# Ranking the last batch beside the shared tiles, row loads queued ahead of stores, and norms on VectorE in a fused graph and mixture-of-experts kernel

## The chip, the cores and the metric

One core of one Trainium2 chip runs the whole program in one launch. The metric is the device time in microseconds (us). The engines are called as the profile calls them: PE is TensorE (matmuls), PEld its weight loads, DVE VectorE, ACT ScalarE, POOL GpSimd, SP SyncE, which here only issues DMAs.

## What is computed

`x` holds 64 graphs of 128 nodes with 128 features, and `adj` their adjacency. Four residual blocks follow each other:

```
x = x + relu(attention(LN(x), adj))                     # graph attention, softmax over neighbours
x = x + shared(LN(x)) + routed(LN(x))                   # see below
x = x + GRU(attention(LN(x), adj), LN(x))               # graph attention, then a GRU cell
x = x + relu(W2[e] . relu(W1[e] . LN(x) + b1[e]) + b2[e])   # e = argmax of 32 router logits, hidden size 32

shared(v) = gelu(v @ W1s + b1s) @ W2s + b2s              # hidden size 512
routed(v) = sum over the top 2 of 8 experts of weight * (gelu(v @ W1p[e] + b1p[e]) @ W2p[e] + b2p[e])
```

All is float32. The kernel makes exact enough products of float32 data by splitting each operand into a high part (type `fp32r`) and a low part and multiplying three times: high with high, low with high, high with low.

## The kernel before

The features stay on chip in `X` (node by feature) and `XNT` (the second norm, transposed). The work is cut into 16 groups of four graphs, 512 nodes each (`GT`, `G`), and runs in three stages, each a function with its own instruction streams for the five engines and a barrier of all engines at its end.

**First stage, `phase_a`.** The first attention block, the second block's norm, its router, and the ranking of its routed rows. The order of the steps on each engine comes from a table, `A_ORDER`: for each step and group a number, and `in_turn` issues every engine's steps by rising number. Every node picks two experts. So that an expert's rows stand together, each of the 16384 picks needs its row in a sorted list of 39 tiles of 512 rows. This is worked out for batches of groups (`BATCH`, before: 2, 2, 4, 4, 4 groups): DVE finds the two largest logits (`top`, `eq`, `key`, `index`, `hot`, L627 to L673), PE counts equal picks with a triangular and an all-ones matrix (`rank`, L883 to L895), and DVE turns the counts into rows (`move_base`, `place` and their followers, L678 to L727). POOL then writes each 128 rows of `rows` to their places in `sorted_rows` in memory by an indirect DMA (`R.scatter`, L346), 128 of them in all. `SOON` of them (60) are issued in the first stage, placed among POOL's other steps, the rest in the second stage. POOL also takes the power -0.5 of each norm's variance (`rstd`, L497). SP loads `x`, `adj` and the expert weights, stores the split weights to `expert_rows`, and clears `sorted_rows` in parts that belong to the batches (`cleared`).

**Second stage, `experts`.** First 16 shared tiles (one group each, weights on chip), then 39 routed tiles (512 sorted rows each, with the weights of the tile's own expert). It is written in plain loops. A tile has four chunks of 128 hidden features. PE transposes rows (`turn_rows`, L1033, routed tiles only), then alternates `up_chunk` of tile n with `down_chunk` of tile n-1 (L1024 to L1026, product by product), and transposes the finished tile n-2 (`turn_y`). ACT rounds rows, applies gelu (L1091, with biases `b1s`, `b1`), and copies finished tiles out. DVE makes the high part (L1150) and the low parts of the hidden values (`r_h_l`, L1158) and rows (`r_x_l`, L1144). After tile 2 DVE works out which expert owns which routed tile (`owners`, which signals `placed`) and in tiles 3 to 7 each tile's biases (`tile_biases`). POOL issues the scatters that are left, waits for `placed`, issues the first three weight fetches (`r_w`, L1003), the last 16 scatters, waits until all have landed (`sorted_out`), and from then on issues one fetch for each tile when the buffer comes free (three buffers). SP issues the four bias loads (L986, ACT waits for them at L1113), then after `sorted_out` the row loads (`r_rows`, L983, three buffers) and the stores of finished rows (L994):

```
for j in range(NP):
    if j + NX < NP:
        load_rows(j + NX)          # waits for x_ps: tile j's rows have been transposed
    sp.wait_ge(y_done, j + 1)      # tile j is finished
    sp.dma_start(stored(R.routed)[j], flat(y[j % NY])).then_inc(y_stored[j % NY], 16)
```

**Third stage, `phase_c`.** POOL gathers the two routed rows of each node (L1316), DVE adds them to `X` (L1352), and the third and fourth block follow, by a table `C_ORDER`, again with 16 groups. It holds two norms for each group. A norm is: DVE's statistics and variance (L1364 to L1398), POOL's power (L1330), DVE's `shift` = -mean * rstd (L1409), and ACT's `c_xn` = rstd * X + shift, four instructions (L1574). PE transposes it (L1696) and goes on to project. The fourth block multiplies every node with the hidden layers of all 32 experts, in eight chunks of four experts (`up0` to `down7`, L1701 to L1703), and keeps the chosen one by a mask.

## Time and profile before

| | |
|---|---|
| median of 3 runs | 1052.25 us (1052.21 to 1060.5) |
| the profiled execution | 1053.44 us |
| its span in the trace | 1051.7 us |
| mean granted PE clock | 0.928 of full speed |
| PE | 890.2 us busy (85% of the span), 4559 matmul groups |
| PEld | 721.6 us (69%) |
| DVE | 780.7 us (74%), 2177 instructions |
| ACT | 663.5 us (63%), 1454 |
| POOL | 386.0 us (37%), 377 |

The busy shares are means over three stages that differ, so the view by stage below has to be read beside them. The row that ends a wait names the engine and the data that released it: `[0.41 <-DMA r_rows<-sorted_rows]` says that the engine sat idle for 0.41 us and went on when a DMA into `r_rows` had landed. The prefixes `a_`, `r_` and `c_` of names are the three stages.

### The profile page before, as it was taken

To read this page: it belongs to the slowest core of one execution; us is meant where nothing else is said; L and a number is where in the kernel's file an instruction comes from. 1 tells how busy PE (TensorE), PEld (TensorE's weight loads), DVE (VectorE), ACT (ScalarE), POOL (GpSimd) and SP (SyncE) were. 2 spreads that over 40 slices of the span, in tenths; PEclk is the share of its full clock that TensorE was granted. 3 is DMA by queue.
4 is the path that set the end of the run, shared out by engine and by line. 5 is a ranking of instruction groups with operands and counts; after the bars stand their busy time and mean duration, and the time that the engine had idled before them with its cause. 6 is when DMAs were issued, how large, how long until landed. Compare 5 with 4: busy or idle time off the path is not lost. (4 is left out here: it accounts for less than half of the span.)

```text
span 1051.7 us, 15097 instructions
## 1 busy us (share of the span) xinstructions
PE 890.2 (85%) x4559; PEld 721.6 (69%) x4559; DVE 780.7 (74%) x2177; ACT 663.5 (63%) x1454; POOL 386.0 (37%) x377
## 2 busy tenths in 40 slices
PE   4787783899798999999998047899999999999997
PEld 3666672677586777777776035778888877777775
DVE  7788984899676777777775356898888888767663
ACT  3876882667556666666666146767777767766542
POOL 2257786787601111111110665766344521000000
PEclk9988985889899999999999557899999999999999
DMA  7768242112416666666663521212111100000000
GB/s 263 277 215 289 77 159 94 45 43 79 152 59 214 218 235 214 218 234 219 214 228 137 141 75 51 53 46 69 41 41 44 51 19 11 11 11 11 21 11 21
DMA packets 68753, 121.16 MB, mean 115 GB/s; under 512 B 9536, under 2 KB 42880, under 8 KB 63680
## 3 DMA queue, kind: packets, MB, share of 16 engines
q1 hardware_dynamic: 54096, 61.12, 17.3%
q0 software_dynamic: 13808, 57.69, 16.7%
q10 hardware_dynamic: 768, 1.38, 0.5%
q8 instruction: 37, 0.61, 0.3%
q14 instruction: 44, 0.36, 0.1%
HBM read 78.74 MB, written 41.42 MB: 114 GB/s over the span
## 5 line engine op out<-in xcount | busy, mean ns | idle before, releaser
L1158 DVE TENSOR_TENSOR r_h_l<-r_hidden,r_h_h 128x512 fp32r<-128x512 f32 x220 | 152.0, 693 | 12.2 <-ACT r_h_h L1097 5.2
L1316 POOL DMA_INDIRECT c_pick<-routed_rows,slot x128 | 129.5, 1012 | 71.0 <-DVE X L1352 35.5
L346 POOL DMA_INDIRECT sorted_rows<-rows,index x128 | 141.6, 1106 | 37.0 <-issue 36.8
L1091 ACT ACTIVATE r_hidden<-r_ps_h,r_bias 128x512 f32<-128x512 f32 x156 | 107.6, 689 | 60.6 <-PE r_ps_h L1026 54.7
L1661 ACT ACTIVATE c_hidden_h<-c_ps_u 128x512 fp32r<-128x512 f32 x128 | 75.9, 595 | 89.5 <-PE c_ps_d L1703 49.5
L1003 POOL DMA_INDIRECT r_w<-expert_rows,r_fetch x39 | 40.5, 1037 | 239.9 <-PE r_ps_y L1026 239.0
L1528 DVE SCALAR_TENSOR_TENSOR c_hidden_l<-c_ps_u,c_hidden_h 128x512 fp32r<-128x512 f32 x128 | 88.0, 688 | 54.3 <-ACT c_hidden_h L1661 53.8
L1150 DVE CAST r_h_h<-r_hidden 128x512 fp32r<-128x512 f32 x204 | 88.5, 434 | 46.5 <-ACT r_hidden L1091 44.8
L1330 POOL TENSOR_TENSOR c_rstd<-c_var,nhalf 128x4 f32<-128x4 f32 x32 | 33.8, 1059 | 197.4 <-DVE c_var L1398 197.1
L1024 PE MATMUL r_ps_h<-r_x_h,r_w 128*128 128x512 f32 x156 | 67.5, 433 | 0.0
L1091 ACT ACTIVATE r_hidden<-r_ps_h,r_b1s 128x512 f32<-128x512 f32 x64 | 43.9, 689 | 35.0 <-PE r_ps_h L1026 31.1
L1024 PE MATMUL r_ps_y<-r_h_h,r_w 128*128 128x512 f32 x156 | 61.3, 393 | 0.0
L1574 ACT ACTIVATE c_xn<-X,c_shift,c_rstd 128x128 f32<-128x128 f32 x128 | 52.6, 485 | 13.5 <-DVE c_shift L1409 13.5
L1026 PE MATMUL r_ps_h<-r_x_h,r_w 128*128 128x512 f32 x156 | 61.2, 392 | 0.0
L1026 PE MATMUL r_ps_y<-r_h_h,r_w 128*128 128x512 f32 x156 | 61.0, 391 | 0.0
L1025 PE MATMUL r_ps_h<-r_x_l,r_w 128*128 128x512 f32 x156 | 60.9, 390 | 0.0
L1025 PE MATMUL r_ps_y<-r_h_l,r_w 128*128 128x512 f32 x156 | 60.8, 390 | 0.0
L497 POOL TENSOR_TENSOR a_rstd<-a_var,nhalf 128x4 f32<-128x4 f32 x32 | 35.5, 1123 | 56.5 <-DVE a_var L573 56.3
L1701 PE MATMUL c_ps_u<-c_xnt_h,c_w_h 128*128 128x512 f32 x128 | 54.5, 426 | 0.2 <-ACT c_hot_t L1654 0.2
L1701 PE MATMUL c_ps_d<-c_hidden_h,c_w_h 128*128 128x512 f32 x128 | 53.2, 415 | 0.7 <-DVE c_hidden_l L1528 0.7
L1785 PE MATMUL c_ps_u<-c_hot_t,c_row_b 128*128 128x512 f32 x128 | 50.6, 395 | 0.0
L1702 PE MATMUL c_ps_d<-c_hidden_l,c_w_h 128*128 128x512 f32 x128 | 50.6, 395 | 0.0
(296 smaller groups left out, 2529.4 us busy)
## 6 DMA issues: line engine op xcount, KB each, us to landing
sorted_rows<-a_no_rows SPq DMA_DIRECT2D x16, 624.0 KB, 5.6
r_rows<-sorted_rows SPq DMA_DIRECT2D x39, 256.0 KB, 3.5
routed_rows<-r_y SPq DMA_DIRECT2D x39, 256.0 KB, 3.2
expert_rows<-a_parts SPq DMA_DIRECT2D x16, 512.0 KB, 4.6
a_x_new<-x SPq DMA_DIRECT2D x16, 256.0 KB, 3.3
a_adj<-adj SPq DMA_DIRECT2D x16, 256.0 KB, 4.8
a_raw<-L_ffn_Wp SPq DMA_DIRECT2D x16, 256.0 KB, 4.6
c_adj<-adj SPq DMA_DIRECT2D x16, 256.0 KB, 3.0
```

Source lines behind the costliest of these rows:

```text
L346: pool.indirect_dma_start(self.sorted, bass.IndirectOffsetOnAxis(ap=self.index[:, k, b:b + 1], axis=0), self.rows[:, b, :], None).then_inc ...
L1024: nc.tensor.matmul(dst, a[0], b[0], start=first, stop=False)
L1025: nc.tensor.matmul(dst, a[0], b[1], start=False, stop=False)
L1026: return nc.tensor.matmul(dst, a[1], b[0], start=False, stop=last)
L1091: nc.scalar.activation(hidden[k % NH][:], ps_h[k % NH][:], ACT.Gelu, bias=by).then_inc(gelu_done, 1)
L1150: nc.vector.tensor_copy(h_h[FC * (n % 2) + c][:], hidden[(FC * n + c) % NH][:]).then_inc(h_high, 1)
L1158: nc.vector.tensor_tensor(h_l[k][:], hidden[(FC * n + c) % NH][:], h_h[k][:].bitcast(F32), ALU.subtract).then_inc(h_low, 1)
L1316: pool.indirect_dma_start(pick[g % 2][:, n, :], None, R.routed, bass.IndirectOffsetOnAxis(ap=R.slot[:, GT * g + t, n % K0:n % K0 + 1], axis=0)
L1528: nc.vector.scalar_tensor_tensor(low[:], ps_u[k % 2][:], 0.0, high[:].bitcast(F32), ALU.max, ALU.subtract).then_inc(S["hidden_low"], 1)
L1574: last = nc.scalar.activation(to[g % 2][:, t, :], X[:, GT * g + t, :], ACT.Identity, bias=shift[g % 3][:, t:t + 1], scale=rstd[g % 3][:, t ...
L1661: nc.scalar.activation(hidden_p[k % 2][0][:], ps_u[k % 2][:], ACT.Relu).then_inc(S["hidden_high"], 1)
L1701: nc.tensor.matmul(dst, a[0], b[0][:], start=first, stop=False)
```

## The change

Five things are changed.

1. **The last batch.** `BATCH` becomes (2, 2, 4, 5, 3), and the last batch (groups 13 to 15) is not ranked in the first stage any more. Its logits stay in PSUM (`R.ps_l`, which is now shared by the stages and lends the second stage its `ps_x`), and DVE ranks it in the second stage in 28 steps (`rank_last`), one behind each chunk of shared tiles 0 to 2 and 4 to 7. PE counts at the head of shared tile 4. POOL waits for step 28 ahead of the last batch's scatters. `owners` moves from behind tile 2 to behind tile 8, and the biases from tiles 3 to 7 to tiles 9 to 13.
2. **Scatters in the first stage.** `SOON` becomes 62, and `A_ORDER` is a new table.
3. **Biases.** The four bias loads are issued by SP in the first stage, behind the setup loads; SP waits for them at the stage's end, and for the clearing of the last batch's part, for which POOL waited before.
4. **Row loads.** SP issues the load of routed tile j+3 ahead of the store of tile j-2; it stood ahead of the store of tile j.
5. **Norms of the third stage.** `shift` is gone; DVE makes `xn` itself by subtracting the mean and multiplying by rstd, in four instructions, in place of ACT. `C_ORDER` is a new table.

The core of the diff:

```diff
-BATCH = (2, 2, 4, 4, 4)
+BATCH = (2, 2, 4, 5, 3)
-SOON = 60
+LAST = NQ - 1
+SOON = 62
...
-    "shift1": "2845 3502 4324 4937 5985 7003 7618 8698 9342 10312 11498 11912 13058 13363 14470 14794",
+    "shift1": "2844 3273 4213 5295 6197 6595 8027 8391 9355 10216 11304 11794 12724 13626 14671 15034",
...
-    "shift": "1995 3445 4404 6255 7960 10431 11799 13169 15406 16973 19289 20142 22909 24446 26855 28563",
-    "xn": "2019 3469 4540 6288 8254 10983 11868 13808 16141 17172 19313 21183 23553 26077 28316 30960",
+    "xn": "1995 3188 4685 6482 7407 10272 11761 14071 16421 18495 20867 23220 24028 26864 29155 30732",
...
+        self.b1s, self.b2s, self.b1, self.b2 = sb("b1s", [P, FC]), sb("b2s", [P, 1]), sb("b1", [P, E0, FC]), sb("b2", [P, E0])
+        self.ps_l = [ctx.enter_context(nc.psum_tensor(f"ps_l{n}", [P, 512], F32)) for n in range(2)]
...
+    def count(self, nc, hots, q):
+
+        size = GT * BATCH[q]
+        nc.tensor.matmul(self.ranks(q), self.earlier[:], hots[:, 0:size + 1, :], start=True, stop=False, skip_group_check=True)
+        for t in range(size):
+            last = nc.tensor.matmul(self.ranks(q)[:, t + 1:size + 1, :], self.ones[:], hots[:, t:t + 1, :].to_broadcast([P, size - t, E0]),
+                                    start=False, stop=(t == size - 1), skip_group_check=True)
+        return last
...
+            for dst, src in ((R.b1s, "L0_ffn_b1s"), (R.b2s, "L0_ffn_b2s"), (R.b1, "L0_ffn_b1p"), (R.b2, "L0_ffn_b2p")):
+                sp.dma_start(dst[:], W[src]).then_inc(b_in, 16)
...
             for k in range(2):
                 sp.wait_ge(w_out[k], 16 * E0)
+            sp.wait_ge(b_in, 64)
+            sp.wait_ge(cleared[LAST], 16 * len(clears(LAST)))
...
-            for dst, src in ((b1s, "L0_ffn_b1s"), (b2s, "L0_ffn_b2s"), (b1, "L0_ffn_b1p"), (b2, "L0_ffn_b2p")):
-                sp.dma_start(dst[:], W[src]).then_inc(b_in, 16)
             sp.wait_ge(sorted_out, 1)
             for j in range(NX):
                 load_rows(j)
-            for j in range(NP):
+            def store_rows(j):
+                finished(sp, y_done, j)
+                sp.dma_start(stored(R.routed)[j], flat(y[j % NY])).then_inc(y_stored[j % NY], 16)
+
+            for j in range(NP + 2):
                 if j + NX < NP:
                     load_rows(j + NX)
-                sp.wait_ge(y_done, j + 1)
-                sp.dma_start(stored(R.routed)[j], flat(y[j % NY])).then_inc(y_stored[j % NY], 16)
+                if j >= 2:
+                    store_rows(j - 2)
...
-            for n in range(SOON, K0 * B - 16):
+            for n in range(SOON, K0 * R.first(LAST)):
+                R.scatter(pool, n)
+            pool.wait_ge(ranked, RANK_STEPS)
+            for n in range(K0 * R.first(LAST), K0 * B - 16):
                 R.scatter(pool, n)
             pool.wait_ge(placed, 1)
...
             for n in range(NT + 2):
+                if n == 4:
+                    pe.wait_ge(ranked, 12)
+                    R.count(nc, hots, LAST).then_inc(counted_ps, 1)
...
             round_rows(0)
-            act.wait_ge(b_in, 64)
...
+            def rank_last(k):
...
+                if k:
+                    dve.wait_ge(ranked, k)
+                if k in (0, 6):
+                    last = nc.vector.tensor_reduce(top, found, AXX, ALU.max)
+                elif k in (1, 7):
+                    last = nc.vector.tensor_tensor(equal, found, wide(top), ALU.is_equal)
...
+                elif k == 12:
+                    dve.wait_ge(counted_ps, 1)
...
+                last.then_inc(ranked, 1)
...
+                    if n < 3:
+                        rank_last(FC * n + c)
+                    elif 4 <= n < 8:
+                        rank_last(FC * (n - 1) + c)
                     if c == 0 and 2 <= n < G + 2:
                         add_y(n - 2)
-                if n == 2:
+                if n == 8:
                     owners()
-                    dve.wait_ge(b_in, 64)
-                if 3 <= n < 4 + FC:
-                    tile_biases(n - 3)
+                if 9 <= n < 10 + FC:
+                    tile_biases(n - 9)
...
-            def shift(n):
-                _, _, mom, _, rstd, shift = moments_of[n]
+            def normal(n):
+                _, _, mom, _, rstd = moments_of[n]
+                to, turned = (xn1, "hot_ps") if n else (xn, "xnt_ps")
 
                 def step(g):
                     finished(dve, S["rstd" + n], g)
-                    vacated(dve, S["xn" + n], g, 3)
-                    nc.vector.scalar_tensor_tensor(shift[g % 3][:], mom[g % 3][:, 0], -1.0, rstd[g % 3][:], ALU.mult,
-                                                   ALU.mult).then_inc(S["shift" + n], 1)
+                    vacated(dve, S[turned], g, 2)
+                    for t in range(GT):
+                        last = nc.vector.tensor_scalar(to[g % 2][:, t, :], X[:, GT * g + t, :], mom[g % 3][:, 0, t:t + 1],
+                                                       rstd[g % 3][:, t:t + 1], ALU.subtract, ALU.mult)
+                    last.then_inc(S["xn" + n], 1)
...
-                    for t in range(GT):
-                        last = nc.scalar.activation(to[g % 2][:, t, :], X[:, GT * g + t, :], ACT.Identity, bias=shift[g % 3][:, t:t + 1],
-                                                    scale=rstd[g % 3][:, t:t + 1])
-                    last.then_inc(S["xn" + n], 1)
```

What stands on the engines where the stages meet and in the loops is shown by four pieces of their programs, in program order; `x9` is nine alike in a row.

POOL around the border of the first and the second stage, before (`a_rstd` is a norm's power, the DMAs into `sorted_rows` are the scatters, those into `r_w` the weight fetches):

```order
L497 TENSOR_TENSOR a_rstd<-a_var,nhalf 128x4
L346 DMA sorted_rows<-rows,index 19968x128 x9
...
L346 DMA sorted_rows<-rows,index 19968x128 x52
L1003 DMA r_w<-expert_rows,r_fetch 128x2048 x3
L346 DMA sorted_rows<-rows,index 19968x128 x16
L1003 DMA r_w<-expert_rows,r_fetch 128x2048 x36
```

The same place of POOL's program after the change:

```order
L517 TENSOR_TENSOR a_rstd<-a_var,nhalf 128x4
L373 DMA sorted_rows<-rows,index 19968x128 x7
...
L373 DMA sorted_rows<-rows,index 19968x128 x50
L1025 DMA r_w<-expert_rows,r_fetch 128x2048 x3
L373 DMA sorted_rows<-rows,index 19968x128 x16
L1025 DMA r_w<-expert_rows,r_fetch 128x2048 x36
```

Seven scatters stand behind the first stage's last rstd, where nine stood, and 50 + 16 in the second stage, where 52 + 16 stood.

SP at the start of the second stage, before (in brackets what each waits for; `r_y` is the finished tile):

```order
L986 DMA r_b1s<-L_ffn_b1s 128x4
L986 DMA r_b2s<-L_ffn_b2s 128x1
L986 DMA r_b<-L_ffn_b1p 128x32
L986 DMA r_b<-L_ffn_b2p 128x8
L983 DMA r_rows<-sorted_rows 128x512 [waits r_sorted_out]
L983 DMA r_rows<-sorted_rows 128x512 x2
L983 DMA r_rows<-sorted_rows 128x512 [waits r_x_ps]
L994 DMA routed_rows<-r_y 128x512 [waits r_y]
L983 DMA r_rows<-sorted_rows 128x512 [waits r_x_ps]
L994 DMA routed_rows<-r_y 128x512 [waits r_y]
```

The same place of SP's program after the change:

```order
L1003 DMA r_rows<-sorted_rows 128x512 [waits r_sorted_out]
L1003 DMA r_rows<-sorted_rows 128x512 x2
L1003 DMA r_rows<-sorted_rows 128x512 [waits r_x_ps] x3
L1010 DMA routed_rows<-r_y 128x512 [waits r_y]
L1003 DMA r_rows<-sorted_rows 128x512 [waits r_x_ps]
L1010 DMA routed_rows<-r_y 128x512 [waits r_y]
```

The bias loads have left the stage, and three loads stand ahead of the first store where one stood, so every later load stands two stores further ahead.

DVE in the third stage, the first group's norm, before (`c_var` is the variance, `c_xnt_h` and `c_xnt_l` the parts of the transposed norm):

```order
L1387 SCALAR_TENSOR_TENSOR c_mom<-c_half,c_stats 128x4
L1388 SCALAR_TENSOR_TENSOR c_mom<-c_half 128x4
L1398 SCALAR_TENSOR_TENSOR c_var<-c_half,c_mom 128x4
L1409 SCALAR_TENSOR_TENSOR c_shift<-c_mom,c_rstd 128x4
L1418 CAST c_xnt_h<-c_xnt 128x512
L1423 TENSOR_TENSOR c_xnt_l<-c_xnt,c_xnt_h 128x512
```

The same norm on DVE after the change:

```order
L1491 SCALAR_TENSOR_TENSOR c_mom<-c_half,c_stats 128x4
L1492 SCALAR_TENSOR_TENSOR c_mom<-c_half 128x4
L1502 SCALAR_TENSOR_TENSOR c_var<-c_half,c_mom 128x4
L1515 TENSOR_SCALAR c_xn<-X,c_mom,c_rstd 128x128 x4
L1525 CAST c_xnt_h<-c_xnt 128x512
L1530 TENSOR_TENSOR c_xnt_l<-c_xnt,c_xnt_h 128x512
```

Four 128x128 instructions stand on DVE in place of one of 128x4; the rest of the norm is as it was.

## Rows read from the trace of the kernel before

**Rows 1.** By stage, core 0: from:to, length, busy us (instructions) per engine, clock, DMA.

```profile
core 0: us, PE busy (x) PEld busy (x) DVE busy (x) ACT busy (x) POOL busy (x), PEclk, DMA share, GB/s
0.00:169.00 169.00, 123.15 (x814) 104.18 (x814) 133.52 (x621) 120.06 (x355) 96.92 (x99) 0.88 0.62 211
169.00:180.70 11.70, 1.22 (x17) 1.13 (x17) 7.84 (x33) 0.00 (x0) 4.51 (x5) 0.50 0.10 32
180.70:280.70 100.00, 94.68 (x400) 73.43 (x400) 86.26 (x153) 65.56 (x104) 78.80 (x71) 0.92 0.22 75
296.60:559.30 262.70, 243.32 (x1187) 193.17 (x1186) 192.25 (x338) 169.87 (x260) 36.67 (x36) 1.00 0.60 210
610.40:675.00 64.60, 47.92 (x189) 38.77 (x189) 44.26 (x154) 38.75 (x110) 44.22 (x45) 0.68 0.21 56
675.00:900.00 225.00, 216.16 (x1142) 178.93 (x1143) 192.54 (x599) 162.00 (x399) 98.00 (x95) 1.00 0.15 40
```

**Rows 2.** Timeline at the first border: start, duration, instruction, idle before and releaser.

```profile
168.96 0.29 DVE L627 TENSOR_REDUCE top<-a_ps_l 128x16 f32<-128x128 f32 x1 [5.26 <-PE a_ps_l L883]
...
178.90 0.18 DVE L727 CAST index<-rank 128x32 uint32<-128x32 f32 x1
...
184.85 0.62 ACT L1080 CAST r_x_h<-XNT 128x512 fp32r<-128x512 f32 x1 [3.51 <-DMA r_b<-L_ffn_b2p]
```

**Rows 3.** Timeline of POOL at the first border.

```profile
173.77 0.96 POOL L346 DMA_INDIRECT sorted_rows<-rows,index  x1 [0.31 <-issue]
180.73 0.16 POOL L1006 IOTA r_tile_i<- 128x39 int32 x1 [6.00 <-POOLq L267]
```

**Rows 4.** The scatters of L346 from 180 to 290 us.

```profile
L346 POOL DMA_INDIRECT sorted_rows<-rows,index x68: 957/1073/2327, 181.4 to 282.7; - x68
```

**Rows 5.** Timeline where the first routed rows are loaded and transposed.

```profile
285.00 4.16 SPq L983 DMA_DIRECT2D r_rows<-sorted_rows  x4
...
287.70 1.12 PE L1033 MATMUL r_ps_x<-ident,r_rows 128*128 128x128 f32 x4 [6.86 <-DMA r_rows<-sorted_rows]
```

**Rows 6.** Timeline of one routed tile, 401.6 to 409.8 us.

```profile
401.67 0.39 PE L1025 MATMUL r_ps_y<-r_h_l,r_w 128*128 128x512 f32 x1
...
401.90 0.39 PE L1026 MATMUL r_ps_y<-r_h_h,r_w 128*128 128x512 f32 x1
...
402.56 1.04 POOL L1003 DMA_INDIRECT r_w<-expert_rows,r_fetch  x1 [6.45 <-PE r_ps_y L1026]
...
402.70 0.66 PE L1033 MATMUL r_ps_x<-ident,r_rows 128*128 128x128 f32 x4 [0.41 <-DMA r_rows<-sorted_rows]
...
405.83 0.32 SPq L994 DMA_DIRECT2D routed_rows<-r_y  x1
...
406.19 0.43 SPq L983 DMA_DIRECT2D r_rows<-sorted_rows  x1
...
409.70 0.66 PE L1033 MATMUL r_ps_x<-ident,r_rows 128*128 128x128 f32 x4 [0.41 <-DMA r_rows<-sorted_rows]
```

**Rows 7.** The row transposes, L1033 on PE: duration ns min/median/max, first and last start.

```profile
L1033 PE MATMUL r_ps_x<-ident,r_rows x156: 270/273/477, 287.7 to 559.4; 128*128 128x128 f32 x156
```

**Rows 8.** The row loads, L983 on SP: from issue to landing.

```profile
DMA to landing us min/median/max: 2.6/3.5/4.3
```

**Rows 9.** The weight fetches, L1003 on POOL, 300 to 560 us.

```profile
DMA to landing us min/median/max: 5.4/5.7/6.9
```

**Rows 10.** Timeline of DVE in a shared tile.

```profile
275.45 0.69 DVE L1158 TENSOR_TENSOR r_h_l<-r_hidden,r_h_h 128x512 fp32r<-128x512 f32 x1 [0.54 <-ACT r_h_h L1097]
276.55 0.69 DVE L1144 TENSOR_TENSOR r_x_l<-XNT,r_x_h 128x512 fp32r<-128x512 f32 x1 [0.40 <-ACT r_x_h L1080]
```

**Rows 11.** Timeline of DVE in the first stage: a norm.

```profile
14.10 1.11 DVE L583 TENSOR_SCALAR a_xn<-a_x_new,a_mom,a_rstd 128x128 f32<-128x128 f32 x4
```

**Rows 12.** Timeline in the third stage: the same norm step there.

```profile
608.47 0.16 DVE L1409 SCALAR_TENSOR_TENSOR c_shift<-c_mom,c_rstd 128x4 f32<-128x4 f32 x1 [1.17 <-POOL c_rstd L1330]
...
608.66 1.65 ACT L1574 ACTIVATE c_xn<-X,c_shift,c_rstd 128x128 f32<-128x128 f32 x4 [10.25 <-DVE c_shift L1409]
```

**Rows 13.** The norms of L1574 on ACT, 675 to 900 us.

```profile
L1574 ACT ACTIVATE c_xn<-X,c_shift,c_rstd x84: 477/483/515, 679.5 to 896.7; 128x128 f32<-128x128 f32 x84
```

163 lines of the change are left out of this document (109 added, 54 removed), and 377 rows, old and new, of tables (A_ORDER, C_ORDER).

## The prediction

> **What bounds the kernel now.** I read the windows by stage first [rows 1]. They show three stages (the third runs to the end). The first (0 to 180.7 us) has no single bound: PE, DVE and ACT are busy 73, 79 and 71% of 169 us, and then come 11.7 us in which PE works 1.2, ACT nothing and DVE 7.8. The second is bound by PE in its tiles, with a hole of 7.0 us at 280.7. In the third, PE is busy 96% from 675 to 900, after a ramp in which it is at 74% and a mean clock of 0.68.
>
> The timeline at the first border explains the 11.7 us [rows 2]: the last logits are done, and DVE ranks the last four groups in a chain from 168.96 to 179.08; every step waits for the one before, nothing runs beside it but POOL's row scatters, and at 180.73 all engines start the second stage. There ACT waits another 3.51 us for the four bias loads.
>
> The hole at 280.7 is POOL's [rows 3 to 5]. POOL leaves the first stage after its 60th scatter at 174.7, waits for the border, and issues 68 scatters and three weight fetches from 181.4 to 283.7, 1.44 us each. Only then do rows load (285.00), and PE transposes the first at 287.70 though it was free at 280.8.
>
> In the routed tiles, the wait before the row transposes is the one to look at [rows 6]: products follow each other at 0.23 us, so the transposes could start at 402.13; they start at 402.70, because the row load was queued on SP behind the store of a finished tile (405.83, then 406.19) and landed just late. The period shown is 7.00 us, 0.57 of it wait. The last transposes start at 559.4 (fourth of their group, so the group at 559.05); the 37 periods from 296.6 take 262.45 us, 7.09 each [rows 1, 7].
>
> **The change part by part, against the profiled execution of 1053.44 us** (span 1051.7; it lies 1.2 above the median of 1052.25).
>
> *The last ranking.* The chain of 10.1 us leaves the border. Its end is no longer DVE's but POOL's. In POOL's order two scatters more (62) stand in the first stage, seven behind the last rstd where nine stood, so behind a last rstd at the same time POOL would be done two issues of 1.27 us [rows 3] sooner, at 172.2 instead of 174.73. Against it stand 55 scatters instead of 51 ahead of that rstd (5.1 us if nothing hides them, though the first of them comes two rstds earlier in the order), a ranking of five groups rather than four, and four bias loads on SP ahead of the second group's rows (0.43 us each, 1.7). So POOL ends between 172.2 and 178.9; I take 175.3, and with the 1.65 us from DVE's end to the new stage [rows 2, 3] the stage starts at 177.0, not 180.7: **-3.7 us** (from +0 to -7).
>
> *The second stage up to its routed tiles.* POOL has 66 scatters instead of 68: 2 x 1.44 = **-2.9 us**, if it never waits. It now waits twice. After 42 scatters (60 us into the stage) it needs the ranking, which ends with shared tile 7; after 8 more (72 us) it needs `placed`, which follows tile 8. The 15 shared tiles before the hole take 100 us, the slow start, `owners` and the biases among them, 6.7 each: eight tiles are 53 us, nine 60, and with `owners` at their end some 65. Both waits end in time, by about 7 us. PE's wait for the last row is thus still POOL's: transposes at 177.0 + 107.0 - 2.9 = 281.1 instead of 287.7, together **-6.6 us**. The ranking's DVE work (7.8 us at 16 graphs, about 7 at 12) is spread over seven tiles, four steps or 1.0 us in each. A tile leaves DVE that much: it waits 0.54 us for ACT's rounded chunk and 0.40 before x_l [rows 10]. PE adds 13 small products where 17 stood at the border, inside its 1.2 us there [rows 1]. Should the cover fail, PE comes up to 3 us later to a wait of 4 us, so nothing is lost. The bias loads' 3.51 us goes the same way: gain for PE, none for POOL. It is counted at nothing; what is late next is POOL.
>
> POOL's own speed is a doubt. A scatter took 957 ns at the shortest, 1073 in the middle and 2327 at the longest beside DVE's work [rows 4], so DVE's small steps could stretch it: at most by their 7 us. By the Trainium skill (SBUF — State Buffer, Who interferes with whom) a DVE instruction in a two-port mode or with two SBUF inputs shuts GpSimd out until it ends; the spread of the scatter times in this trace agrees, and by that rule most of those 7 us would be added.
>
> *Row loads ahead of stores.* SP now issues load j+3 ahead of store j-2, on the transposes of tile j+1, two tiles before its use. The load lands in 3.5 us, 4.3 at most [rows 8], of 13: the wait goes. What is late next? The weights. A fetch starts 0.66 us after the start of the last product of the tile that frees its buffer (402.56 against 401.90 in rows 6) and lands 5.4 to 6.9 us later, 5.7 in the middle [rows 9]: ready at 6.4, against a need at about 7.0 when the period is 6.43. So 7.00 - 0.57 = 6.43 is open to PE; some fetches of 6.9 will stick out, and I take 6.5: 262.45 - 37 x 6.5 = **-22 us** (from -24.5 at 6.43 down to -5 at 6.95).
>
> *The last stage's norms on DVE.* Removed from ACT: 32 steps of four at 0.48 us; removed from DVE: 32 shifts of 0.15. Added to DVE: 32 steps of four TENSOR_SCALAR 128x128, at the 1.11 us that four of the same operation take in the first stage [rows 11 to 13]. One norm is then 1.1 us instead of 0.19 + 1.65, 0.75 sooner. The chain of waits runs through five of ACT's norms between 608 and 705 us, one of which is shown, so the ramp gains 5 x 0.75 = 3.7. From 675 to 900 lie 21 norms (84 instructions of ACT). PE is busy 96% there, and DVE would rise from 192.5 of 225 us (86%) by 1.0 us a norm, 20 us, to 94%. The new order relieves this: DVE's last add of picked rows comes after 76 of the 128 expert chunks, not 64, so the front work thins out. I take **-3.5 us** (from -8, a ramp that also regains its clock sooner, to +8, half a microsecond of PE wait in each of 16 groups).
>
> **Sum:** -6.6 - 22 - 3.5 = -32.1: 1021.3 profiled, 1020 to 1021 on the scale of the median. I say 1021. About 1% can be told from no change here.
>
> **The rivals.**
> *The weights become the wait.* The rows' load now starts with the fetch instead of 3.6 us after it. If this stretches landing to its longest shown, 6.9 us, the period is about 6.95 and this part gives 5 us: 1038. For it: the fetch has only 0.6 us to spare. Against: the longest landing was met with a load and a store beside it, and DMA is at 60% in that window. The Trainium skill (DMA: Bandwidth & Descriptors, Issuing engines are not separate DMA queues) has all queues interleave on the same 16 DMA engines; no row here shows load and fetch started together.
> *DVE or POOL eats the border and the last stage.* Scatters stretched by 7 us, or DVE at 94% holding back PE by 0.5 us a group (+8 instead of -3.5): 1028 to 1033.
> *The load gains nothing.* If the row wait is something other than the queue behind the store, 22 us stay away: 1043, no change. Against: the load follows the store by 0.36 us, and 406.19 + 3.5 is 409.69, where the next transposes start (409.70).
> *Slower, by the last stage.* DVE, nearly full, works in order, and each of PE's down products needs one of its results. If DVE sets the pace and PE's holes bring its clock towards the lower level (1.2 GHz), as in the ramp (0.68 on average), every group grows. The gains of 28.6 us ahead of it are used up at 1.8 us a group; at 3 us a group in 16 groups the time is 1053.4 - 28.6 + 48 = 1073. For it: DVE's 86% before anything is added. Against: ACT gets two norms or 3.3 us a group lighter, so its results come sooner, and from 900 on DVE has less to do.
>
> **How the numbers follow.** My forecast (1011 to 1030) 0.66; weights 0.12; DVE or POOL 0.12; nothing from the loads 0.05; slower by the last stage 0.03; a first stage much later or another mishap near the old time 0.02. Range: 1011, the low ends of two terms together, to 1037, which takes in the second case and most of the first; some 0.15 lie outside. Faster by over 1% (below 1041.7): 0.91; within 1%: 0.06; slower: 0.03.
>
> **What would show it.** The second stage's first instruction at 175 to 179, behind a POOL scatter and not behind DVE; the first row transposes near 281 with PE still waiting; a period of 6.4 to 6.6 with no wait on the row load, and any left on r_w; in the last stage the ramp over by about 3 us sooner measured from the stage's start, DVE above 90% up to 900, and PE at 96% still. I am wrong if the period stays near 7, if PE waits for DVE's hidden_l or X in each group, or if the first stage ends later than 180.7.

## The result

The changed kernel takes 999.4 us (median of 4 runs, 994.18 to 1001.9) against 1056.38 us for the kernel before beside it: ratio 0.9448, interval 0.9401 to 0.9496, so 57 us faster by the medians and 53 to 63 by the interval. The forecast was 1021 us, with 1011 to 1037 as its range: the direction is right, the size is not, and the time lies below the range. The profiled execution took 994.18 us with a span of 992.4 us, 59.3 less than the 1051.7 before.

The windows by stage of the kernel after come first; the columns are those of [rows 1], and the cuts are at the same events.

```profile
0.00:168.00 168.00, 127.45 (x818) 107.41 (x818) 134.07 (x620) 119.38 (x355) 98.34 (x103) 0.86 0.62 214
168.00:177.45 9.45, 0.07 (x1) 0.00 (x0) 0.00 (x0) 0.00 (x0) 2.68 (x3) 0.50 0.08 28
177.45:276.60 99.15, 90.39 (x414) 70.75 (x414) 91.26 (x186) 66.90 (x106) 73.96 (x71) 0.98 0.24 81
283.00:524.30 241.30, 238.96 (x1192) 196.99 (x1191) 192.05 (x339) 165.61 (x260) 36.40 (x35) 1.00 0.66 229
575.10:632.70 57.60, 41.57 (x176) 34.31 (x176) 43.41 (x154) 28.78 (x80) 40.56 (x41) 0.71 0.20 55
632.70:857.70 225.00, 225.00 (x1205) 189.21 (x1202) 217.10 (x680) 143.49 (x349) 105.36 (x98) 1.00 0.15 43
```

The border still has 9 us in which nothing runs but POOL. The routed tiles are now 99% PE. The last row is the surprise: from 632.7 to 857.7 PE is busy in all of 225 us, where it was 96% before, although DVE has risen from 86% to 96%.

To see where the 59 us come from, both spans are cut at six events: the second stage's first instruction, the first and the last row transposes, PE's first transposes of a third-stage norm, and the first and the last expert product (`c_ps_u`). All starts are read from the instruction views.

| part | before | after | moved | forecast |
|---|---|---|---|---|
| first stage and border | 180.7 | 177.5 | -3.2 | -3.7 |
| second stage to the first row transposes | 107.0 | 99.1 | -7.9 | -2.9 |
| first to last row transposes | 271.7 | 248.1 | -23.6 | -22 |
| on to PE's first third-stage transposes | 51.1 | 50.4 | -0.7 | 0 |
| from there to the first expert product (ramp) | 61.3 | 57.6 | -3.7 | -3.7 |
| first to last expert product (steady part) | 370.8 | 350.7 | -20.1 | about 0 |
| tail | 9.1 | 9.0 | -0.1 | 0 |

One part carries most of the miss: 20 us in the steady part of the last stage. The first, second and fifth row vary between executions of the same code by about as much as they moved here; means over several executions stand below.

**The border.** These are rows of the timeline at the first border of the kernel after.

```profile
166.69 0.69 DVE L752 TENSOR_TENSOR w2s_l<-a_raw,w2s_h 128x512 fp32r<-128x512 f32 x1 [1.28 <-ACT w2s_h L847]
...
170.33 0.96 POOL L373 DMA_INDIRECT sorted_rows<-rows,index  x1 [0.30 <-issue]
...
177.46 0.16 POOL L1028 IOTA r_tile_i<- 128x39 int32 x1 [6.17 <-POOLq L268]
```

DVE is done at 167.4 and POOL at 171.29, yet the next stage starts only 6.17 us later. Before, that distance was 6.00 us ([rows 3]: 174.73 to 180.73), and DVE's chain ended 1.65 us ahead of the start. Which of the two opened the new stage is seen in the other executions with the first stage of before: in experiments 2, 4, 9, 10 and 11 the stage starts 6.00 to 6.03 us behind POOL's last scatter, and 1.07 to 1.65 us behind DVE's end (experiment 5, with 6.47 and 2.12, fits neither). POOL's distance is the steady one, so POOL's end set this border already, and taking DVE's chain away alone should have given next to nothing, though no run tried it alone; the gain is POOL's earlier end.

**The first routed rows and a routed tile.** The timeline of the kernel after where [rows 5] was read, and then one tile as in [rows 6].

```profile
273.92 3.65 SPq L1003 DMA_DIRECT2D r_rows<-sorted_rows  x4
...
276.57 0.66 PE L1058 MATMUL ps_l<-ident,r_rows 128*128 128x128 f32 x4 [2.85 <-DMA r_rows<-sorted_rows]
```

```profile
400.11 0.60 PE L1058 MATMUL ps_l<-ident,r_rows 128*128 128x128 f32 x4
...
400.54 1.04 POOL L1025 DMA_INDIRECT r_w<-expert_rows,r_fetch  x1 [5.37 <-PE r_ps_y L1051]
...
403.18 0.32 SPq L1010 DMA_DIRECT2D routed_rows<-r_y  x1
...
403.54 0.43 SPq L1003 DMA_DIRECT2D r_rows<-sorted_rows  x1
...
406.50 0.60 PE L1058 MATMUL ps_l<-ident,r_rows 128*128 128x128 f32 x4
```

The period shown is 6.39 us, and no wait stands before the transposes. The 37 periods from 284.65 to 524.38 us take 239.73 us, 6.48 each, where they took 7.09. The store is still issued just ahead of a load (403.18, 403.54); the load now serves the tile after the next but one, and not the next. It is issued 3.00 us behind the weight fetch (400.54), where it was 3.63 behind it.

In two of the 37 periods PE stops at the first product of a tile, which needs that tile's weights:

```profile
420.46 0.47 PE L1049 MATMUL r_ps_h<-r_x_h,r_w 128*128 128x512 f32 x1 [0.58 <-issue]
...
518.34 0.47 PE L1049 MATMUL r_ps_h<-r_x_h,r_w 128*128 128x512 f32 x1 [1.69 <-DVE r_x_l L1171]
```

The weight fetch issued at 413.33 took 7.0 us to land, that of 510.09 took 8.2: they landed at 420.33 and 518.29, and PE went on 0.13 and 0.05 us later. The profile does not name the fetch ("issue" is a wait for nothing that it shows, and L1171 makes the low part of the next tile's rows), but these are waits for weights, 2.3 us in all.

**The wait that was there.** The view of waits of the kernel before, from 675 to 1040 us, names what engine and line waited, for whom, us in total, times, and the longest. This is its first row for PE.

```profile
PE c_ps_d L1795 <- DVE X L1536: 14.9, 14, 1.7
```

L1795 is the first product of a group into `c_ps_d` (in `down0`); `X` L1536 is DVE's add of the finished group, which reads that bank. One such place in the timeline of the kernel before:

```profile
746.28 0.60 PE L1696 MATMUL c_ps_d<-ident,c_y 128*128 128x128 f32 x4
...
746.91 0.69 DVE L1536 TENSOR_TENSOR X<-X,c_ps_d 128x512 f32<-128x512 f32 x1 [0.45 <-PE c_ps_d L1696]
...
747.75 0.47 PE L1795 MATMUL c_ps_d<-c_hot_t,c_row_b 128*128 128x512 f32 x1 [0.87 <-DVE X L1536]
```

And the same three instructions of one group after:

```profile
748.69 0.60 PE L1789 MATMUL c_ps_d<-ident,c_y 128*128 128x128 f32 x4
...
750.28 0.68 DVE L1643 TENSOR_TENSOR X<-X,c_ps_d 128x512 f32<-128x512 f32 x1
...
752.38 0.39 PE L1888 MATMUL c_ps_d<-c_hot_t,c_row_b 128*128 128x512 f32 x1
```

Before, the bank is rewritten 1.47 us after the transposes and nothing stands between them, so PE stands still for DVE's add. After, it is rewritten 3.69 us later, behind 14 other products, and no wait is left. The new table moved `turn_y` of a finished group away from the next `down0`. Its numbers say so: for the fourth group 17290 against 17334 for the `down0` behind it before, 16644 against 17086 after.

How much of the 20.1 us this accounts for is read from the whole steady part. The windows of the kernel before, of experiment 2 below (in which only this wait is attacked) and of the kernel after:

```profile
671.80:1042.60 370.80, 353.12 (x1840) 290.11 (x1839) 288.43 (x822) 247.75 (x598) 105.32 (x103) 1.00 0.11 30
```

```profile
667.70:1025.80 358.10, 350.93 (x1842) 290.05 (x1841) 288.22 (x823) 247.60 (x600) 106.80 (x104) 1.00 0.11 31
```

```profile
632.70:983.40 350.70, 349.19 (x1843) 290.72 (x1841) 310.74 (x908) 210.10 (x494) 111.40 (x104) 1.00 0.11 32
```

PE is idle for 17.7 us before (353.12 of 370.80 busy) and for 1.5 after; 16.2 of the 20.1 us are idle time, and 3.9 are PE's busy time, which is longer around stops.

### The profile page after: what moved, and what is told of

It is laid out like the page before. It is cut to its first block and busy times, and to the rows that moved or that the text cites. A ratio compares the mean times of both kernels' runs of the same rounds, so it can differ in the third digit from the quotient of the medians.

```text
span 992.4 us, 15050 instructions
## 1 busy us (share of the span) xinstructions
PE 875.1 (88%) x4559; PEld 721.0 (73%) x4559; DVE 801.4 (81%) x2272; ACT 611.9 (62%) x1326; POOL 382.4 (39%) x377
## 5 line engine op out<-in xcount | busy, mean ns | idle before, releaser
L1420 POOL DMA_INDIRECT c_pick<-routed_rows,slot x128 | 132.2, 1033 | 86.3 <-DVE X L1456 52.0
L373 POOL DMA_INDIRECT sorted_rows<-rows,index x128 | 133.3, 1041 | 40.4 <-issue 36.5
L1119 ACT ACTIVATE r_hidden<-r_ps_h,b1s 128x512 f32<-128x512 f32 x64 | 44.0, 689 | 34.4 <-PE r_ps_h L1051 25.4
L1795 PE MATMUL c_ps_d<-c_hidden_l,c_w_h 128*128 128x512 f32 x128 | 50.5, 395 | 0.0
L1796 PE MATMUL c_ps_d<-c_hidden_h,c_w_l 128*128 128x512 f32 x128 | 50.5, 394 | 0.0
```

The costliest lines, as they stand in the source:

```text
L373: pool.indirect_dma_start(self.sorted, bass.IndirectOffsetOnAxis(ap=self.index[:, k, b:b + 1], axis=0), self.rows[:, b, :], None).then_inc ...
L1119: nc.scalar.activation(hidden[k % NH][:], ps_h[k % NH][:], ACT.Gelu, bias=by).then_inc(gelu_done, 1)
L1420: pool.indirect_dma_start(pick[g % 2][:, n, :], None, R.routed, bass.IndirectOffsetOnAxis(ap=R.slot[:, GT * g + t, n % K0:n % K0 + 1], axis=0)
L1795: nc.tensor.matmul(dst, a[0], b[1][:], start=False, stop=False)
L1796: return nc.tensor.matmul(dst, a[1], b[0][:], start=False, stop=last)
```

## The experiments

Each kernel is timed against the kernel before on its own chip; before had medians of 1047.7 us (experiments 1 to 4), 1050.95 (5 to 8) and 1051.45 (9 to 12). The parts are cut as above; the profiled executions, all in us:

| kernel | start of 2nd stage | to first rows | routed | ramp | steady | span |
|---|---|---|---|---|---|---|
| before | 180.7 | 107.0 | 271.7 | 61.3 | 370.8 | 1051.7 |
| 2 `turn_y` early | 180.5 | 105.7 | 271.7 | 59.9 | 358.1 | 1035.8 |
| 4 loads ahead | 179.2 | 101.6 | 251.9 | 59.9 | 370.8 | 1023.5 |
| 5 norms on DVE | 181.9 | 107.9 | 271.5 | 60.9 | 381.2 | 1062.9 |
| 9 both of 2 and 4 | 179.8 | 104.4 | 252.6 | 56.3 | 358.1 | 1011.1 |
| 10 both of 2 and 5 | 186.4 | 108.3 | 275.8 | 59.1 | 359.7 | 1048.8 |
| 11 biases late | 180.2 | 106.3 | 273.4 | 58.5 | 371.0 | 1048.9 |
| after | 177.5 | 99.1 | 248.1 | 57.6 | 350.7 | 992.4 |
| 1 `turn_y` late | 174.9 | 97.3 | 250.6 | 53.6 | 366.4 | 1002.5 |
| 3 norms on ACT | 180.2 | 97.9 | 249.2 | 63.0 | 364.7 | 1015.4 |
| 6 stores first | 178.1 | 97.4 | 271.6 | 58.4 | 350.7 | 1015.2 |
| 7 fewer early scatters | 172.6 | 113.7 | 251.6 | 53.3 | 350.7 | 1001.3 |
| 8 biases back | 173.9 | 99.9 | 246.8 | 53.2 | 350.8 | 983.9 |
| 12 after again | 175.9 | 102.5 | 247.8 | 57.4 | 350.7 | 993.5 |

The steady part repeats to 0.2 us wherever its code is the same (370.8 to 371.0, 350.7 to 350.8, 358.1 twice). The first stage, the way to the first rows and the ramp differ by 5 to 7 us between executions of the same code (the first stage of before takes 179.2 to 186.4 us in seven of them); a few us there prove nothing.

**1. Only `turn_y` and its add back, in the kernel after.** New numbers for two rows of the table, in groups 1 to 13:

```diff
-    "turn_y": "9834 12265 14502 16644 19021 21493 ...
+    "turn_y": "9834 12472 14665 17042 19349 21633 ...
-    "add_experts": "10039 12409 14615 16882 19232 21570 ...
+    "add_experts": "10039 12557 14750 17127 19434 21718 ...
```

> The kernel after, with only PE's transposes of the finished experts' output (turn_y, into c_ps_d) and DVE's add of it moved back to where they stood before: right ahead of the next group's first write of c_ps_d, in groups 1 to 13. Theory A (the last stage lost 1.1 us a group to DVE's add between the transposes and that write, and the new order's six or more products between them hide it): 13 waits of 0.9 us idle come back on that write, 1.1 us each with the pipeline's refill, so +14 us on the kernel after (about 1013 where that is 999). Rival B (the 20 us came from a lighter ACT or another part of the new order): within 3 us of the kernel after, and PE's idle time before that write stays under 3 us in all.

Measured: 1004.45 us, ratio 0.9601 (0.9543 to 0.9659) against 0.9448 for the kernel after. The steady part went from 350.7 to 366.4, +15.7, and the waits of this kernel from 630 to 990 us have the row again:

```profile
PE c_ps_d L1888 <- DVE X L1643: 12.2, 13, 1.4
```

Theory A holds: 13 waits of 0.94 us. All of PE's waits in the steady part are 12.4 us more than in the kernel after (13.8 against 1.4), and PE's busy time is 3.3 us more (352.52 against 349.19), together 1.2 us for each stop.

**2. Only `turn_y` and its add moved ahead, in the kernel before.**

```diff
-    "turn_y": "9689 12517 14913 17290 19667 22046 ...
+    "turn_y": "9689 12222 14618 17132 19509 21888 ...
-    "add_experts": "9774 12677 15013 17401 19749 22170 ...
+    "add_experts": "9774 12322 14718 17232 19609 21988 ...
```

> The kernel before, with only turn_y and the add moved ahead, so that six or more products stand between the transposes and the next write of c_ps_d in groups 1 to 11. Theory A: -12 us (11 groups of 1.1 us), 1040 where before is 1052, the third stage shorter by that and everything else as it was. Rival B: within 3 us of before; a lower bound of A is -5 if ACT's output comes too late for the earlier transposes and PE waits there instead.

Measured: 1036.55 us, ratio 0.9881 (0.9834 to 0.9928). The steady part is 358.1, -12.7, and the wait is down to the three groups in which nothing was won:

```profile
PE c_ps_d L1795 <- DVE X L1536: 4.2, 3, 1.7
```

A move of two rows of numbers thus gives 1.2% by itself. Theory A is confirmed from the other side. What is left between this kernel's 358.1 and the 350.7 of the kernel after is in the windows above: 5.7 us of PE's idle time (7.2 against 1.5) and 1.7 us of busy time. Its waits have names too: the 4.2 us shown, and 1.6 us of PE waiting for ACT's `c_xn` (2 times). The new table has neither, so most of the 7.4 us are the same wait in the last groups.

**3. Norms on ACT again, with the new table.** The third stage's code is that of before (the shift on DVE, the norm on ACT), the table that of after, with the shift one number ahead of the norm:

```diff
+    "shift": "1994 3187 4684 6481 7406 10271 ...
     "xn": "1995 3188 4685 6482 7407 10272 ...
...
-                        last = nc.vector.tensor_scalar(to[g % 2][:, t, :], X[:, GT * g + t, :], mom[g % 3][:, 0, t:t + 1],
-                                                       rstd[g % 3][:, t:t + 1], ALU.subtract, ALU.mult)
+                        last = nc.scalar.activation(to[g % 2][:, t, :], X[:, GT * g + t, :], ACT.Identity, bias=shift[g % 3][:, t:t + 1],
+                                                    scale=rstd[g % 3][:, t:t + 1])
```

> The kernel after with its order table, but the third stage's norms made by ACT again (DVE makes the shift). Theory A (order, not engine): the ramp is 3.7 us longer, from 675 on at most 3 us more, so +4 to +7 us on the kernel after. Rival B (a lighter ACT gave the 20 us): +15 to +24 us, with PE waiting for ACT's hidden parts or probabilities in every group. Rival C (DVE was too full, norms on DVE cost time): up to 5 us faster than after.

Measured: 1014.42 us, ratio 0.9657 (0.9596 to 0.9717), some 2% above the kernel after. Steady part 364.7, +14.0, ramp 63.0, +5.4. Theory A's "at most 3 us" was wrong, and the size is rival B's (15 us by the medians, some 22 by the ratios). B's mechanism, a wait for ACT in every group, is not what is seen. From 645 to 1000 us PE waits for ACT in several places:

```profile
PE c_ps_m L1802 <- ACT c_hot_t L1760: 2.4, 3, 0.9
...
PE c_ps_m L1802 <- ACT c_xn L1680: 2.1, 4, 1.2
...
PE c_ps_f L1821 <- ACT c_xnt L1689: 1.6, 1, 1.6
```

The whole of PE's waits there is 8.7 us, against 1.4 in the kernel after. That is 7.3 us of the 14.0; most of the rest is PE's busy time, 354.82 us against 349.19 in the steady part. The new table places its steps for norms that are done on DVE. Whether a table made for norms on ACT would reach 350.7 us too was not tried.

**5. Norms on DVE, with the table of before.** The reverse pairing: before, with the norms of the kernel after at the numbers at which ACT made them.

> The kernel before with its own order table, but the third stage's norms made by DVE at the places where ACT made them (the shift is gone). Theory A: the ramp up to the first expert product 3 to 4 us shorter, the waits of PE for DVE's add (14.9 us) all still there, the steady part within 4 us of before: 1044 to 1050 where before is 1052. Rival B (the norms on DVE alone give the last stage's gain, whatever the order): -15 us or more, with the steady part from the first to the last expert product near 351 us instead of 371. Rival C (DVE at 94% holds PE back in an order not made for it): +5 us or more, with waits for r_hidden or c_hidden_l on PE.

Measured: 1062.15 us, ratio 1.013 (1.0067 to 1.0194): slower. The steady part is 381.2, +10.4, with this in the view of waits from 675 to 1050 us:

```profile
PE c_ps_d L1782 <- DVE X L1537: 19.7, 14, 2.3
```

Rival C's size holds (+5 us or more), but not the waits that it named, for the hidden parts: these are 2.0 us. A fuller DVE comes later to its add, and PE is waiting for just that: this row grew by 4.8 us, from 14.9, all of PE's waits by 6.0, from 17.7, and PE's busy time by 4.3. The ramp gained nothing (60.9).

**10. The same, with `turn_y` moved ahead as in 2.**

> The kernel before with its table, norms on DVE and turn_y moved ahead. Theory G (with PE's wait on DVE's add gone, a DVE that is up to 5 points fuller costs nothing, and the norms on DVE are worth a few us): steady part from the first to the last expert product 351 to 356 us, at or below the 358.1 of norms on ACT with turn_y ahead. Theory H (norms on DVE cost 10 us wherever the table was made for ACT's norms): steady part 364 to 369.

Measured: 1048.37 us, ratio 0.9956 (0.9891 to 1.0021). Steady part 359.7. The window says more than the time:

```profile
675.00:900.00 225.00, 221.28 (x1173) 183.52 (x1172) 212.52 (x676) 138.56 (x332) 105.93 (x101) 1.00 0.15 42
```

Of the 10.4 us that norms on DVE cost in the old table, 8.8 go when `turn_y` stands ahead. H is refuted. G is half right: DVE at 94% (212.52 of 225) costs only 1.6 us once PE does not wait for its add, but it gives nothing either. The last stage's cases side by side, steady part in us:

| | norms on ACT | norms on DVE |
|---|---|---|
| table of before | 370.8 | 381.2 |
| table of before, `turn_y` ahead | 358.1 | 359.7 |
| table of after, `turn_y` back | not run | 366.4 |
| table of after | 364.7 | 350.7 |

**4. Only the row loads ahead of the stores, in the kernel before.** The edit is that of the change's loop on SP.

> The kernel before with only SP's row loads issued ahead of the stores of two tiles earlier. Theory: period of a routed tile 7.09 to 6.40, PE no longer waits for r_rows, -23 us, all of it between the first row transposes and the last. Rival: part of it depended on the other edits (weights late in some tiles): -10 us or less, with PE or its weight loads waiting for r_w.

Measured: 1025.78 us, ratio 0.978 (0.9735 to 0.9825). Routed stage 251.9, -19.8; PE has no wait for `r_rows` behind the first tile. But it stops five times at the first product of a tile, 5.7 us in all, the longest named as a wait for DVE and the others as "issue". Four of the five end within 0.11 us of the landing of a weight fetch that took 6.8 to 8.8 us; for the fifth the trace has no landing. One of the four:

```profile
408.76 0.47 PE L1028 MATMUL r_ps_h<-r_x_h,r_w 128*128 128x512 f32 x1 [1.42 <-issue]
```

The fetch for it was issued at 400.80 and took 7.9 us: 408.70. So the weights did become the wait in a few tiles. This kernel gains 3.8 us less in the routed stage than the whole change, and it has 3.4 us more of such stops (5.7 against 2.3).

**6. The stores first again, in the kernel after.**

```diff
-            for j in range(NP + 2):
+            for j in range(NP):
                 if j + NX < NP:
                     load_rows(j + NX)
-                if j >= 2:
-                    store_rows(j - 2)
+                store_rows(j)
```

> The kernel after with the row load of tile j+3 queued behind the store of tile j-1 and ahead of that of tile j, as before. Theory: the period of a routed tile goes back from 6.40 to about 7.1, +24 us, with PE waiting for r_rows in every tile; nothing else moves. Rival: other edits of the change (a routed stage that starts earlier, rows in other buffers) hold part of the gain: +10 us or less.

Measured: 1014.63 us, ratio 0.9668 (0.96 to 0.9736). Routed stage 271.6, +23.5, and from 283 to 547 us:

```profile
PE ps_l L1057 <- DMA r_rows<-sorted_rows: 20.9, 29, 1.5
```

PE has none of the stops for weights here. The queue behind the store was the cause, in both directions.

**9. The two reorderings alone, 2 and 4 together.**

> The kernel before with only two reorderings: SP's row loads issued ahead of the stores, and turn_y with its add moved ahead in 11 groups. No operation is added, removed or given to another engine. Theory: they act in different stages and add up, 20 to 24 us in the routed stage and 12.7 us in the last: 1016 to 1019 where before is 1052, ratio 0.965 to 0.97, routed stage 248 to 252 us and steady part 358 us. Rival: they collide (the transfers of the one are paid again in the other): under 25 us in all.

Measured: 1015.92 us, ratio 0.9626 (0.9544 to 0.9709). Routed 252.6, steady 358.1: they add up, 19.1 and 12.7, 32 us of the 59, without one operation added or moved to another engine. (The whole is 3.7% or 39 us faster; the rest of it lies in the parts that vary.) What stays to the kernel after, 18.7 us between the profiled executions, is 2.3 in the first stage, 5.3 to the first rows, 4.5 in the routed tiles, 0.5 behind them and 7.4 in the steady part, with 1.3 in the ramp the other way. The parts of the change that act on the first two, the last ranking and the new first table, were not run alone.

**7. 54 scatters in the first stage instead of 62.**

```diff
-SOON = 62
+SOON = 54
...
-    "scatter22": "- - - - - - - 14777 - - - - - - - -",
...
-    "scatter29": "- - - - - - - 15811 - - - - - - - -",
```

> The kernel after with 54 scatters in the first stage instead of 62, the other 8 at the head of the second. Theory D (the border opens 6.1 us after POOL's last scatter, and the first routed rows 5 us after its very last one, so POOL's queue is one chain through both): the second stage starts 7 to 8 us sooner (at about 170, where another engine or a DMA takes over), the first row transposes come at the same time as in the kernel after within 2 us, PE waits for r_rows 8 to 10 us longer there, and the total is the same within 3 us. Rival E (the border is set by something else that ends by 177): the start stays at 177, the row transposes come 10 us later, +10 us. Rival F (in the kernel after PE and not POOL sets the end of the shared tiles): an earlier start is worth up to 8 us less time.

Measured: 1000.11 us, ratio 0.95 (0.9408 to 0.9592), against 0.9448: no difference beyond the intervals. POOL's and DVE's rows at its border:

```profile
163.91 1.04 POOL L509 TENSOR_TENSOR a_rstd<-a_var,nhalf 128x4 f32<-128x4 f32 x1 [0.55 <-DVE a_var L585]
...
172.64 0.16 POOL L1020 IOTA r_tile_i<- 128x39 int32 x1 [7.68 <-POOLq L260]
```

```profile
170.18 0.69 DVE L744 TENSOR_TENSOR w2s_l<-a_raw,w2s_h 128x512 fp32r<-128x512 f32 x1 [1.27 <-ACT w2s_h L839]
```

POOL is done at 164.95 and the stage starts 1.77 us after DVE's end at 170.87, so the border is now DVE's: measured from the last rstd the start is 8.7 us away, where it was 16.3 (161.14 to 177.46). The first row transposes are 122.4 us behind that rstd instead of 115.4, and PE's wait for them is 17.4 us instead of 2.85. So D is right on the border and on the wait moving to the hole, and wrong on the sizes: the rows come 7 us later where it said within 2, and PE waits 14.6 us longer where it said 8 to 10. The eight issues cost 8 x 1.27 = 10.2 us behind the border and save 7.6 ahead of it, which is 2.6 of them; scatters of 1.11 us in the mean against 1.07 are another 3.0 over 74; the rest is open. The profiled execution is the slowest of its four (1003.03 us, the others 988.19 to 1001.38), so some of this may be chance. E's border, which was to stay at 177, is refuted, though its 10 us of loss lie inside the interval; F's 8 us of gain lie outside it.

**8. The bias loads back in the second stage, in the kernel after.** The four `dma_start` and their waits moved back to SP's, ACT's and DVE's second-stage programs.

> The kernel after with the four bias loads back on SP at the head of the second stage, waited for by ACT and by DVE there. Theory: ACT waits about 3.5 us at the start, PE's shared tiles come 3.5 us later; 2.8 us of that is inside PE's wait for the first routed rows in the profiled kernel after, so +1 to +3.5 us in all, and the first stage is unchanged within 1 us (the loads beside its setup cost nothing). Rival: the first stage gets up to 2 us shorter without them, so the sum is 0.

Measured: 989.95 us, ratio 0.9434 (0.9379 to 0.9488): no difference from 0.9448. ACT does wait again:

```profile
177.97 0.62 ACT L1106 CAST r_x_h<-XNT 128x512 fp32r<-128x512 f32 x1 [3.48 <-DMA b<-L_ffn_b2p]
```

but the first rows are transposed 99.9 us after the stage's start, inside the 97.3 to 102.5 of the other kernels with the code of after. Moving the loads is worth too little to be seen, as it was costed; the 1 to 3.5 us expected of this experiment did not show.

**11. `owners` and the biases late, in the kernel before.**

```diff
-                if n == 2:
+                if n == 8:
                     owners()
                     dve.wait_ge(b_in, 64)
-                if 3 <= n < 4 + FC:
-                    tile_biases(n - 3)
+                if 9 <= n < 10 + FC:
+                    tile_biases(n - 9)
```

> The kernel before with owners behind shared tile 8 and the tiles' biases in tiles 9 to 13, as in the kernel after; the ranking stays in the first stage. It tells whether the long scatters go with DVE's bias work: theory S (they do): the mean scatter of the second stage, 1.14 us before, stays at 1.1 or more, and the long ones move to tiles 9 to 13. Rival T (they go with how POOL's and DVE's steps happen to fall in tiles 3 to 7): the mean falls to 1.04 to 1.07 as in the kernels after. POOL's wait for the owners (about 66 us into the stage, needed at 66 us) may add up to 3 us.

Measured: 1054.28 us, ratio 1.0015 (0.9941 to 1.0089). The mean scatter stays at 1.12 us, but the long ones move. The scatters of the kernel before in tiles 3 to 7 and then in the 36 us behind them (duration ns min/median/max):

```profile
L346 POOL DMA_INDIRECT sorted_rows<-rows,index x23: 957/1362/1482, 211.5 to 246.0; - x23
```

```profile
L346 POOL DMA_INDIRECT sorted_rows<-rows,index x25: 957/982/1479, 246.0 to 282.7; - x25
```

The same two stretches of experiment 11, whose biases are worked out in the second:

```profile
L346 POOL DMA_INDIRECT sorted_rows<-rows,index x26: 957/962/2371, 211.2 to 246.4; - x26
```

```profile
L346 POOL DMA_INDIRECT sorted_rows<-rows,index x21: 957/1199/1482, 246.4 to 281.1; - x21
```

The long scatters moved with DVE's bias work, as theory S says. But the same work does not always lengthen them. Experiment 4 has the code of before up to its routed tiles, with its biases in tiles 3 to 7 too, and there the scatters stay short:

```profile
L346 POOL DMA_INDIRECT sorted_rows<-rows,index x26: 955/973/1479, 208.0 to 241.7; - x26
```

Its mean over the second stage is 1.06 us, so over six executions of the code of before the mean goes from 1.06 to 1.16 us, and the 1.12 of this experiment decides nothing between S and T. The bias work is where long scatters can stand; whether they do depends also, as T says, on how the steps of POOL and DVE happen to meet.

DVE's bias products of 128x312 take 0.70 to 0.77 us in four tiles and 0.47 to 0.48 in the fifth. This is not the scatters' doing. The kernel before has the same, with scatters of 1.48 and 1.36 us beside the fifth (238.29 and 240.08):

```profile
234.03 0.71 DVE L1182 TENSOR_TENSOR r_part<-r_chosen,r_b 128x312 f32<-128x312 f32 x1
...
240.52 0.48 DVE L1182 TENSOR_TENSOR r_part<-r_chosen,r_b 128x312 f32<-128x312 f32 x1
```

The first four read a column of `b1`, whose numbers stand four apart, and the fifth reads `b2`, whose numbers stand side by side; that this is the reason was not tried.

**12. The kernel after once more.**

> The kernel after once more, beside the three others, for the spread of its parts between executions: steady part 350.7 us to 0.2, routed stage 247 to 252, first stage anywhere from 174 to 180, the whole 990 to 1002.

Measured: 993.93 us, ratio 0.9473 (0.9399 to 0.9547). The steady part is the same, and the way to the first rows is 3.4 us longer than in its first execution, with a mean scatter of 1.11 instead of 1.07 us. So a part of the 7.9 us in the table above is chance: over the kernels with the code of after up to the first rows (after, 1, 3, 6, 12) it is 98.8 us in the mean, over those with the code of before (before, 2, 4, 5, 9, 10) 105.8, which is 7.0 apart. The first stage takes 177.3 us in the mean of the same five and 181.2 in those six and experiment 11, 3.9 apart.

## Why the prediction was off, point by point

**The border: right in sum, wrong in the way.** -3.7 was forecast and -3.2 came. But POOL ended at 171.29, ahead of even the lower end of 172.2 to 178.9, and the new stage came 6.17 us behind it, not 1.65. I had read the 1.65 us from DVE's end and applied it to POOL. [Rows 3] held the other distance, 6.00 us behind POOL's last scatter, and I took it for waiting on DVE. Two misses cancelled. In the six executions in which POOL ended last with its code of after (after, 1, 3, 6, 8, 12) the distance is 6.17 us each time. That the sum came out is luck.

**To the first rows: right mechanism, term too small.** POOL set the first row transposes, and its waits for the ranking and for `placed` cost nothing, as forecast. The term was -2.9 for two scatters less; the means over executions are 7.0 us apart. The rest, some 4 us, is that the scatters became shorter: 1.06 us in the mean over five executions against 1.13 over six, which is 4 us over 66. Single executions overlap (1.04 to 1.11 and 1.06 to 1.16), and why the mean fell is open. The doubt about POOL's speed pointed the wrong way: I feared that DVE's ranking steps would stretch the scatters by up to 7 us. Ahead of the bias work, where the ranking steps stand in the code of after, its scatters take 1.02 to 1.08 us in the mean of each execution, and in the code of before, without these steps, 1.07 to 1.19. The Trainium skill (SBUF — State Buffer, Who interferes with whom) says that DVE in a two-port mode and GpSimd shut each other out for a whole instruction, and that a DVE instruction with two SBUF inputs contends with a GpSimd instruction that reads SBUF. As the prediction read it, the ranking steps should have cost most of 7 us, and the traces do not agree. Experiments 4 and 11 show that the long scatters stand in the tiles of the bias work, and not in every execution.

**The routed tiles: right, and one rival came in small.** The 37 periods take 6.48 us each against 6.5, 22.7 us less than before against 22, and 23.6 with the first tile's; alone it is -19.8 (experiment 4), undone +23.5 (experiment 6). The 6.5 allowed for some fetches that stick out, and two did, for 2.3 us. So the rival in which the weights become the wait is a real mechanism, at 2.3 us here and 5.7 in experiment 4 and not at 17. Its cause as the prediction gave it, that the rows' load now starts with the fetch, did not come: SP still meets the load behind a store, 3.00 us after the fetch, where the prediction had it leave on a tile's transposes, together with the fetch. These are the landing times in the kernel after of the row loads, and of the weight fetches:

```profile
DMA to landing us min/median/max: 2.5/4.3/6.0
```

```profile
DMA to landing us min/median/max: 5.6/6.1/8.2
```

Against [rows 8, 9] the loads take 0.8 us more in the middle and the fetches 0.4, their longest 8.2 instead of 6.9. The Trainium skill (DMA: Bandwidth & Descriptors, Issuing engines are not separate DMA queues) has all queues share the same DMA engines. The trace fits it, with a DMA share of 0.66 instead of 0.60 and both kinds of transfer slower, but does not show that the sharing is the reason.

**The last stage: here the prediction failed.** The step reads: "PE is busy 96% there, and DVE would rise from 192.5 of 225 us (86%) by 1.0 us a norm", with -3.5 for the whole stage, from -8 to +8. The ramp's 3.7 us came (59.2 us in the mean over before, 2, 4, 9 and 11, and 55.6 over after, 1, 6, 7, 8 and 12), but by luck in part. The granted clock in the ramp is 0.78 in experiments 1, 7, 8 and 9 and 0.67 to 0.73 in the others, and at the same clock the ramps differ less: 56.3 us (9) against 53.2 to 53.6 (1, 7, 8) at 0.78, and 58.5 (11) against 57.6 and 57.4 (after, 12) at 0.71. Nor are five norms 0.75 us sooner the cause by themselves: with only the norms moved the ramp was 60.9 and 59.1 (experiments 5 and 10), with the new table and norms on ACT 63.0 (experiment 3). The steady part gained 20.1 us where I had nothing. I read 96% as full and asked only whether the new order could hurt. The missing 4% had one name, a wait of PE for DVE's add in each of 14 groups, 14.9 us in the view of waits, and with what PE loses in a stop it is worth 12.7 us in 11 groups (experiment 2) and 15.7 in 13 (experiment 1). Both the wait and its removal could be seen beforehand: in PE's order before, `c_ps_d<-c_hot_t` stands directly behind `c_ps_d<-ident,c_y`, and after, 14 products lie between. I looked at DVE's order in that stage and never at PE's. With the three groups that experiment 2 left as they were, 4.2 us idle and some 0.8 of busy time at 0.26 us a stop (experiment 1: 3.3 us in 13 stops), this wait is worth some 18 of the 20.1 us, an estimate; PE's waits for ACT's `c_xn`, 1.6 us, are most of the rest. What stays open is why norms on ACT cost 14 us in the new table: PE's waits show half of it.

**The rival on the slower side was a real mechanism.** "If DVE sets the pace" happens in experiment 5: +10.4 us, 0.7 us a group, with DVE at 92% (208 of 225). It was decided by the order of work and not by DVE's share: at 94% with `turn_y` ahead it costs 1.6 (experiment 10), at 96% with the new table nothing. The granted clock was 1.00 from 675 to 900 us in both and 0.99 over the steady part of experiment 5, so the second half of that rival did not happen.

**The biases** were costed at nothing, and experiment 8 agrees.

## What to carry to other kernels

An engine that is busy 96% in a stage has 4% with a name: ask the view of waits for it before judging a new order, and look at the order of the bounding engine itself for pairs of "read the bank elsewhere" and "write it again" that stand side by side. Two edits that only reorder (a load ahead of a store in a queue, transposes six or more products away from the next write of their bank) gave 32 of 59 us here. A wait that the profile calls "issue", or puts down to an engine that was not needed, can be a DMA: compare the end of the wait with the landing times. When one wait is taken away in a loop, look for the next one in its longest cases and not in its middle: here the fetches that took 7 us or more. Moving work to another engine and planning the order anew belong together: the norms on DVE cost 10 us with the old table, and norms on ACT cost 14 with the new one.
